# Graph attention on one core: sums of two more edge steps per block move from VectorE to TensorE and ScalarE

## The chip, the cores and the metric

The kernel runs on one core of a Trainium2 chip. The metric is the device time of one execution in microseconds (us), the median of several runs. The engines are named as the profile names them: PE (TensorE, with PEld for its weight loads and PEq for its sequencer, which issues for both), DVE (VectorE), ACT (ScalarE), POOL (GpSimd) and SP (SyncE).

## The reference

One layer of a graph transformer over 6250 nodes of width 256, 8 heads, and 106250 edges sorted by destination:

```python
Q, K, V = h @ Wq, h @ Wk, h @ Wv              # each as (n, H, HD)
score = einsum('ehd,ehd->eh', K[src], Q[dst]) / sqrt(HD) + edge_bias
m = segment_max(score, dst)
ex = exp(score - m[dst])
attn = ex / segment_sum(ex, dst)[dst]
out = segment_sum(attn[:, :, None] * V[src], dst) @ Wp + bp
h1 = layer_norm(h + out, ln1_g, ln1_b)
y = layer_norm(h1 + gelu(h1 @ W1 + b1) @ W2 + b2, ln2_g, ln2_b)
return layernorm(x + y)
```

## The kernel before

The kernel has four stages: tables and projections (keys with values go to DRAM, queries stay in SBUF), the **edge loop**, a merge of nodes that were cut by a step's border, and a loop over 50 tiles of 125 nodes. The change is in the edge loop, which takes the time from about 233 to 1566 us of the span.

The edge loop works on 880 steps of 128 edges in 110 blocks of 8 steps. Each engine runs its own program in a fixed order, written out by hand as `slot(b, ...)`; a hardware loop holds three slots (36 turns, and two blocks behind it), and the engines meet in counting semaphores alone. In the slot of block b the engines already work on the scores of b+1 and the queries of b+2:

- POOL gathers the keys and values of a block by 8 indirect DMAs (L523) once `kv_free` says that a block's buffer is free, which DVE does behind `weigh(6)`.
- PE `pick_q` (L649) picks the query rows of two steps by one-hot matmuls, from a tile whose number it reads into a register first (`load_tiles`, L636, two numbers). DVE multiplies them with the keys (`multiply`, L879), reduces (`reduce`, L885) and finishes the scores (`finish_score`, L893). PE turns the scores (`turn_score`, L658), DVE scans for the maxima of the segments (`scan_forward` L901, `scan_back` L910), PE turns those back (`turn_max`, L685), DVE subtracts (`subtract_max`, L915) and ACT takes the exponential (L795).
- DVE `weigh` (L925) multiplies two steps' values by their probabilities into one half of `xw`, and PE `sums(b, j)` (L696) adds the edges of each of two steps up by destination, into one of four PSUM tiles `o_ps`.
- The sums of a step are then added to the tile of `t_acc` (in SBUF) that the step belongs to. Of steps 0 to 5 DVE does it, `accumulate(j)` (L937). Of steps 6 and 7 PE adds the old tile in PSUM by a matmul with an identity, `add_sums` (L705), and ACT writes the whole back, `put_sums` (L814). `BY_PE = 6` is the first step that goes the second way. The additions of all steps are in one order: `acc_done` counts them, and each waits for the one before.
- ACT copies four rows of every step's sums (`copy_cut`, L809, behind the addition of the step, and counted by `cut_copied`), and makes the one-hot tables from PE's `hot_rows` and `hot_mod` (L667, L677; ACT L783).
- The tile numbers are read by each engine at its slot's start or soon after it: PE by L636, ACT by L821, DVE by L947.

Of the kernel before, what the change touches and what calls it, by code (L numbers as in the profile page):

```python
# [29 lines left out]
STEPS = E_TILES + T_TILES - 1  # L30
BLK = 8
BLOCKS = STEPS // BLK
BY_PE = 6
RING = 3
CT = 7
TAB = CT * P
# [365 lines left out]
def edge_loop(nc, dram, sbuf):  # L402
# [5 lines left out]
    with ExitStack() as ctx:  # L408
# [221 lines left out]
        def _(pe):  # L630
            pe.wait_ge(consts, 5)

            def load_tiles(turn, q, pair):
                pe.wait_ge(tiles_in[q], 16 * turn + 16)
                pe.sem_inc(pe_go, 1)
                return nc.values_load_multi_w_load_instructions(  # L636
                    tiles[0:1, q, 2 * pair:2 * pair + 2], engines=[PE], min_val=0, max_val=T_TILES - 1,
                    skip_runtime_bounds_check_because="a count of at most T_TILES - 1 comparisons")[1]
# [21 lines left out]
            def hot_rows(b, turn, q, half, n):  # L660

                if half == 0:

                    pe.wait_ge(row_in[q], 16 * turn + 16)

                pe.wait_ge(hot_used, n + 1)
                nc.tensor.matmul(hot_ps[:], grid[ROW_AT, :], rowf[q][:, half * 512:(half + 1) * 512],  # L667
                                 start=True, stop=True).then_inc(hot_made, 1)
# [18 lines left out]
            def sums(b, j, more):  # L687

                if j % 4 == 0:

                    pe.wait_ge(hot_used, 4 * b + (6 + j // 2 if more else 5 + j // 4))
                pe.wait_ge(x_ready, BLK // 2 * b + j // 2 + 1)
                for j in (j, j + 1):

                    pe.wait_ge(cut_copied, BLK * b + j + 1)
                    last = nc.tensor.matmul(o_ps[j % 4][:, 0:XC], sum_w[:, j * P:(j + 1) * P], xw[:, j % 4, :],  # L696
                                            start=True, stop=j < BY_PE)
                    if j < BY_PE:
                        last.then_inc(summed, 1)
# [8 lines left out]
            def slot(b, turn, q, more, more2, more3):  # L708
                q1, q2 = (q + 1) % RING, (q + 2) % RING
                t1, t2 = turn + 1 if q >= 2 else turn, turn + 1 if q >= 1 else turn  # L710
                n = 4 * b + 7
                tile0 = load_tiles(turn, q, BY_PE // 2)
                if more3:
                    hot_rows(b + 2, t2, q2, 1, n)
                sums(b, 0, more)
                if more:
                    pick_q(b + 1, q1, 3, load_tiles(t1, q1, 3))
                sums(b, 2, more)
                if more2:
                    pick_q(b + 2, q2, 0, load_tiles(t2, q2, 0))  # L720
                sums(b, 4, more)
                if more:
                    hot_mod(t1, q1, 0, n + (1 if more3 else 0))
                    turn_score(b + 1, q1)
                if more2:
                    pick_q(b + 2, q2, 1, load_tiles(t2, q2, 1))
                if more3:
                    hot_rows(b + 3, turn + 1, q, 0, n + 2)
                sums(b, 6, more)
                if more:  # L730
                    turn_max(b + 1)
                    hot_mod(t1, q1, 1, n + (3 if more3 else 1))
                add_sums(b, tile0, 6)
                if more2:
                    pick_q(b + 2, q2, 2, load_tiles(t2, q2, 2))
                add_sums(b, tile0, 7)
# [32 lines left out]
        @block.scalar  # L769
        def _(act):  # L770
            act.sem_inc(cut_copied, 4)
            act.sem_inc(hot_used, 1)
            for half in range(2):
                act.sem_inc(cut_stored[half], 16)
            act.wait_ge(consts, 5)
            act.wait_ge(grid_in, 32)
            for at in (64, 32):
                nc.scalar.activation(grid[at:at + KN, :], grid_f[at:at + KN, :], ACT.Copy).then_inc(grid_ready, 1)

            def hot(dst, n):  # L780

                act.wait_ge(hot_made, n + 1)
                nc.scalar.activation(dst, hot_ps[:], ACT.Relu, scale=-1.0, bias=one[:]).then_inc(hot_used, 1)  # L783

            def hot_rows(q, half, n):

                hot(pick_t[:, q, half * 512:(half + 1) * 512], n)

            def hot_mod(half, n):

                hot(sum_w[:, half * 512:(half + 1) * 512], n)

            def exponential(b):
                act.wait_ge(diff_ready, b + 1)
                nc.scalar.activation(prob[:], diff[:], ACT.Exp).then_inc(prob_ready, 1)  # L795

            def keep_max(b):

                act.wait_ge(max_ready, b + 1)
                nc.scalar.activation(kept[:, :, bass.ds(b, 1)], seg_max[:, 0:P:P - 1].unsqueeze(2),  # L800
                                     ACT.Copy).then_inc(max_kept, 1)

            def copy_cut(b, j):

                act.wait_ge(acc_done, BLK * b + j + 1 + 1)
                if j % 4 == 0:

                    act.wait_ge(cut_stored[j // 4], 16 * b + 16)
                nc.scalar.activation(lanes[96:P, j, :], o_ps[j % 4][96:P, 0:XC], ACT.Copy).then_inc(cut_copied, 1)  # L809

            def put_sums(b, j, tile):

                act.wait_ge(summed, BLK * b + j + 1 + 4)
                nc.scalar.activation(t_acc[:, bass.ds(tile[j - BY_PE], 1), :], o_ps[j % 4][:, 0:XC].unsqueeze(1),  # L814
                                     ACT.Copy).then_inc(acc_done, 1)

            def slot(b, turn, q, more, more3):
                n = 4 * b + 7
                act.wait_ge(tiles_in[q], 16 * turn + 16)
                act.sem_inc(act_go, 1)  # L820
                tile = nc.values_load_multi_w_load_instructions(  # L821
                    tiles[0:1, q, BY_PE:BLK], engines=[mybir.EngineType.Activation], min_val=0, max_val=T_TILES - 1,
                    skip_runtime_bounds_check_because="a count of at most T_TILES - 1 comparisons")[1]
                if more3:
                    hot_rows((q + 2) % RING, 1, n)
                copy_cut(b, 0)
                copy_cut(b, 1)
                copy_cut(b, 2)
                if more:
                    hot_mod(0, n + (1 if more3 else 0))  # L830
                copy_cut(b, 3)
                if more3:
                    hot_rows(q, 0, n + 2)
                copy_cut(b, 4)
                copy_cut(b, 5)
                if more:
                    exponential(b + 1)
                    keep_max(b + 1)
                put_sums(b, 6, tile)
                if more:  # L840
                    hot_mod(1, n + (3 if more3 else 1))
                copy_cut(b, 6)
                put_sums(b, 7, tile)
                copy_cut(b, 7)

            for n in range(5):
                hot_rows(n // 2, n % 2, n)
            for half in range(2):
                hot_mod(half, 5 + half)
            exponential(0)  # L850
            keep_max(0)
            with act.Fori(0, TURNS) as k:
                for q in range(RING):
                    slot(RING * k + q, k, q, True, True)
            for b in range(RING * TURNS, BLOCKS):
                slot(b, TURNS, b % RING, b + 1 < BLOCKS, False)

            act.wait_ge(kept_turned, 1)
            act.wait_ge(x_ready, BLK // 2 * BLOCKS)
            nc.scalar.activation(diff[0:BLOCKS, :], turn_ps[0:BLOCKS, 0:L], ACT.Copy)  # L860
            nc.scalar.activation(prob[0:BLOCKS, :], turn_ps[0:BLOCKS, L:2 * L], ACT.Copy)
            act.drain().then_inc(kept_copied, 1)

        @block.vector
        def _(dve):
# [51 lines left out]
            def slot(b, turn, q, more, more2):  # L917
# [14 lines left out]
                def accumulate(j):  # L932
                    dve.wait_ge(summed, BLK * b + j + 1 + 4)

                    dve.wait_ge(acc_done, BLK * b + j + 1)
                    at = t_acc[:, bass.ds(tile[j], 1), :]
                    V.tensor_tensor(at, at, o_ps[j % 4][:, 0:XC].unsqueeze(1), ALU.add).then_inc(acc_done, 1)  # L937
# [23 lines left out]
                    finish_score(b + 1, t1, q1)  # L961
                accumulate(3)
                weigh(6)
                accumulate(4)

                dve.wait_ge(x_ready, BLK // 2 * b + BLK // 2)
                dve.sem_inc(kv_free, 1)
                if more:
                    scan_forward(b + 1, t1, q1)
                accumulate(5)  # L970
                if more:
                    scan_back(b + 1, q1, True)
                if more2:

# [764 lines left out]
```

## Time and profile before

| what | value |
|---|---|
| median of 3 runs | 2102.26 us (2099.06 to 2102.95) |
| the profiled execution | 2107.97 us, of which its span from first to last instruction 2106.2 us |
| busy share of the span | PE 87%, PEld 58%, DVE 78%, ACT 50%, POOL 54% |
| granted clock of TensorE, mean | 0.944 of 2.4 GHz; 0.99 from 400 to 1550 us |

The shares are means over all stages. A PE end is modelled, since matmuls are pipelined, so what PE costs is read from one start to the next. Work that an engine's sequencer does itself (a tile number into a register, a wait) is in no busy time.

### The profile page before, as it was taken

The numbers are of one execution on the slowest core, as the hardware profiler recorded it, in microseconds if no ns is written. First come the engines' busy times: TensorE is split into PE (matmuls) and PEld (weight loads), VectorE is DVE, ScalarE is ACT, GpSimd is POOL, SyncE is SP. The second block draws the span as 40 slices with busy tenths as digits, with TensorE's granted clock in tenths as the row PEclk, the third lists the DMA queues.
The fourth block names the chain that finished last, engine by engine and source line by source line (L and its number), as shares of the span: only waits on it lengthen the run. The fifth ranks groups of instructions, "written<-read, shape, count | busy, mean of one in ns | idle before, by whom it ended". The sixth has DMA issues, their size and how long they took to land. (4 is left out here: it accounts for less than half of the span.)

```text
span 2106.2 us, 49129 instructions
## 1 busy us (share of the span) xinstructions
PE 1824.1 (87%) x9975; PEld 1214.5 (58%) x9975; DVE 1645.8 (78%) x3672; ACT 1060.2 (50%) x2573; POOL 1147.5 (54%) x1260
## 2 busy tenths in 40 slices
PE   7668599999999999999999999999974299999998
PEld 2226355555555555555555555555542299999997
DVE  2403588899899899899899899899866288888886
ACT  2224355555555555555555555555542155555554
POOL 6200456666666666666666666666621255555554
PEclk9878799999999999999999999999985599999999
DMA  4554556666666666666666666666634311111110
GB/s 163 140 126 142 144 163 185 188 183 188 188 174 191 179 191 185 181 190 185 178 186 188 178 186 189 179 188 187 177 103 126 118 38 47 49 44 44 47 49 23
DMA packets 165791, 305.88 MB, mean 145 GB/s; under 512 B 58580, under 2 KB 95270, under 8 KB 165765
## 3 DMA queue, kind: packets, MB, share of 16 engines
q0 software_dynamic: 72432, 238.98, 40.1%
q1 hardware_dynamic: 91733, 64.38, 10.9%
q10 hardware_dynamic: 1600, 2.23, 0.3%
q8 instruction: 10, 0.16, 0.0%
q14 instruction: 16, 0.13, 0.0%
HBM read 273.42 MB, written 32.08 MB: 145 GB/s over the span
## 5 line engine op out<-in xcount | busy, mean ns | idle before, releaser
L523 POOL DMA_INDIRECT b_kv<-d_kv,b_idx x880 | 848.3, 964 | 465.1 <-issue 254.4
L696 PE MATMUL b_o_ps<-b_xw,b_sum_w 128*128 128x264 f32 x1760 | 516.3, 417 | 25.7 <-ACT b_lanes L809 19.2
L809 ACT ACTIVATE b_lanes<-b_o_ps 32x264 f32<-32x264 f32 x880 | 325.1, 381 | 325.9 <-DVE t_acc L937 309.7
L649 PE MATMUL b_q_ps<-q_parts,b_pick_t 128*128 x2640 | 403.2, 283 | 51.8 <-issue 37.6
L649 PEld LDWEIGHTS b_q_ps<-q_parts,b_pick_t 128*128 128x128 bf16 x2640 | 256.6, 97 | 243.5 <-issue 167.8
L879 DVE TENSOR_TENSOR b_prod<-b_kv,b_q_ps 128x512 f32<-128x512 f32 x440 | 299.9, 682 | 123.8 <-DMA b_kv<-d_kv,b_idx 86.4
L696 PEld LDWEIGHTS b_o_ps<-b_xw,b_sum_w 128*128 128x128 f32 x1760 | 303.9, 192 | 135.7 <-issue 48.5
L925 DVE TENSOR_TENSOR b_xw<-b_kv,b_prob 128x528 f32<-128x528 f32 x440 | 312.8, 711 | 1.7 <-PE b_o_ps L705 1.1
L885 DVE TENSOR_REDUCE b_score<-b_prod 128x16 f32<-128x512 f32 x440 | 299.3, 680 | 3.9
L937 DVE TENSOR_TENSOR t_acc<-t_acc,b_o_ps 128x264 f32 x660 | 276.7, 419 | 9.5 <-PE b_o_ps L696 0.8
L783 ACT ACTIVATE b_pick_t<-b_hot_ps,b_one 128x512 bf16<-128x512 f32 x221 | 151.8, 687 | 132.3 <-PE b_hot_ps L667 110.4
L1481 PE MATMUL n_up_ps<-n_h_t,w_W 128*128 128x125 f32 x1600 | 192.5, 279 | 0.5 <-ACT n_h_t L1525 0.5
L1481 PEld LDWEIGHTS n_up_ps<-n_h_t,w_W 128*128 128x128 f32 x1600 | 183.9, 193 | 2.6 <-ACT n_h_t L1525 0.7
L783 ACT ACTIVATE b_sum_w<-b_hot_ps,b_one 128x512 f32<-128x512 f32 x220 | 150.5, 684 | 43.1 <-PE b_hot_ps L677 43.1
L1412 POOL TENSOR_TENSOR n_rstd<-n_mv,n_power 125x1 f32<-125x1 f32 x150 | 94.4, 638 | 142.7 <-DVE n_mv L1591 142.7
L1533 ACT ACTIVATE n_act_t<-n_up_ps,w_b 128x125 f32<-128x125 f32 x400 | 113.0, 367 | 98.6 <-PE n_up_ps L1481 98.4
L705 PE MATMUL b_o_ps<-t_acc,b_keep_t 128*128 x440 | 157.3, 439 | 2.0 <-ACT t_acc L814 1.3
L233 PE MATMUL a_kv_ps<-a_wkv,a_xc 128*125 128x512 f32 x200 | 104.6, 681 | 49.4 <-DMA a_xc<-in_xT 26.6
L667 PE MATMUL b_hot_ps<-b_lanes,b_grid 5*128 5x512 bf16 x221 | 86.0, 389 | 42.5 <-issue 23.6
L233 PEld LDWEIGHTS a_kv_ps<-a_wkv,a_xc 128*125 128x125 f32 x200 | 41.3, 214 | 113.0 <-issue 60.5
L814 ACT ACTIVATE t_acc<-b_o_ps 128x264 f32 x220 | 85.8, 390 | 36.9 <-PE b_o_ps L705 33.1
L386 DVE TENSOR_TENSOR a_kvst<-a_q_ps,q_parts 128x512 f32<-128x512 f32 x15 | 10.3, 691 | 107.3 <-DMA d_kv<-a_kvst 98.5
(214 smaller groups left out, 2137.5 us busy)
## 6 DMA issues: line engine op xcount, KB each, us to landing
b_kv<-d_kv,b_idx POOLq DMA_INDIRECT x880
d_kv<-a_kvst SPq DMA_DIRECT2D x50, 253.9 KB
a_xc<-in_xT SPq DMA_DIRECT2D x20, 628.0 KB, 9.6
d_t<-t_acc SPq DMA_DIRECT2D x1, 6445.3 KB
n_t_in<-d_t SPq DMA_DIRECT2D x50, 128.9 KB
n_x_in<-in_x SPq DMA_DIRECT2D x50, 125.0 KB
out<-n_res SPq DMA_DIRECT2D x50, 125.0 KB
b_lanes<-d_nq SPq DMA_DIRECT2D x111, 32.2 KB
```

The lines of the kernel that those rows point to most:

```text
L233: last = nc.tensor.matmul(kv_ps[m % 2][0:NT, :], xc[:, n, c, NT * i:NT * i + NT], wkv[:, c, :], start=(c == 0), stop=(c == 1))
L523: nc.gpsimd.indirect_dma_start(out=kv[:, q * BLK + j, :], out_offset=None, in_=dram["kv"], in_offset=bass.IndirectOffsetOnAxis(ap=idx[:, q ...
L649: last = nc.tensor.matmul(q_ps[pair % 2][:, j % 2, :], pick_t[:, q, j * P:(j + 1) * P], q_parts[:, bass.ds(tile[j % 2], 1), part * DIM:(pa ...
L696: last = nc.tensor.matmul(o_ps[j % 4][:, 0:XC], sum_w[:, j * P:(j + 1) * P], xw[:, j % 4, :], start=True, stop=j < BY_PE)
L705: nc.tensor.matmul(o_ps[j % 4][:, 0:XC], keep_t[:], t_acc[:, bass.ds(tile[j - BY_PE], 1), :], start=False, stop=True).then_inc(summed, 1)
L783: nc.scalar.activation(dst, hot_ps[:], ACT.Relu, scale=-1.0, bias=one[:]).then_inc(hot_used, 1)
L809: nc.scalar.activation(lanes[96:P, j, :], o_ps[j % 4][96:P, 0:XC], ACT.Copy).then_inc(cut_copied, 1)
L879: V.tensor_tensor(prod[:, pair % 2], kv[:, q * BLK + 2 * pair:q * BLK + 2 * pair + 2, 0:DIM], q_ps[pair % 2][:], ALU.mult).then_inc(prod_d ...
L885: V.tensor_reduce(score[:, q, 2 * H * pair:2 * H * (pair + 1)], prod[:, pair % 2].rearrange("p s (h d) -> p (s h) d", d=HD), axis=AX.X, op ...
L925: ins = V.tensor_tensor(xw[:, j % 4:j % 4 + 2, :].rearrange("p s (h c) -> p s h c", c=HC), kv[:, q * BLK + j:q * BLK + j + 2, DIM:KVC].rea ...
L937: V.tensor_tensor(at, at, o_ps[j % 4][:, 0:XC].unsqueeze(1), ALU.add).then_inc(acc_done, 1)
L1481: ins = nc.tensor.matmul(up_ps[half][:, m, 0:NT], w1[:, c, f * P:(f + 1) * P], h1_t[:, c, :], start=(c == 0), stop=(c == KC - 1))
```

## The change

`BY_PE` becomes 4. So steps 4 and 5 go the way of 6 and 7. DVE loses `accumulate(4)` and `accumulate(5)`, and reads four tile numbers instead of six. PE gets `add_sums(b, tile0, 4)` between `hot_rows` and `sums(b, 6)`, and `add_sums(b, tile0, 5)` behind `sums(b, 6)`, ahead of `turn_max`; at the slot's start it reads the four tile numbers by two loads of two. ACT gets `put_sums` of 4 and 5, each ahead of the `copy_cut` of its step, and reads four numbers by one load. `sums` counts `summed` for steps under 4 alone, and `add_sums` for the others.

```diff
-BY_PE = 6
+BY_PE = 4
...
-                tile0 = load_tiles(turn, q, BY_PE // 2)
+                tile0 = load_tiles(turn, q, 2) + load_tiles(turn, q, 3)
...
                 if more3:
                     hot_rows(b + 3, turn + 1, q, 0, n + 2)
+                add_sums(b, tile0, 4)
                 sums(b, 6, more)
+                add_sums(b, tile0, 5)
                 if more:
                     turn_max(b + 1)
                     hot_mod(t1, q1, 1, n + (3 if more3 else 1))
...
                 if more3:
                     hot_rows(q, 0, n + 2)
+                put_sums(b, 4, tile)
                 copy_cut(b, 4)
+                put_sums(b, 5, tile)
                 copy_cut(b, 5)
...
                 weigh(6)
-                accumulate(4)
 
                 dve.wait_ge(x_ready, BLK // 2 * b + BLK // 2)
                 dve.sem_inc(kv_free, 1)
                 if more:
                     scan_forward(b + 1, t1, q1)
-                accumulate(5)
-                if more:
                     scan_back(b + 1, q1, True)
```

On PE, in the middle of a slot, between `hot_rows` (L667) and `turn_max` (L685), L696 is `sums(b, 6)` and L705 is `add_sums`. An ISA row computes an address, and of L705 it is also the one that waits for `acc_done`. The difference of the two programs there:

```order
 L667 MATMUL b_hot_ps<-b_lanes,b_grid 128x512
+L705 ISA
+L705 MATMUL b_o_ps<-t_acc,b_keep_t 128x264
-L695 REGISTER_ALU
-L696 MATMUL b_o_ps<-b_xw,b_sum_w 128x264
-L695 REGISTER_ALU
-L696 MATMUL b_o_ps<-b_xw,b_sum_w 128x264
+L695 REGISTER_ALU
+L696 MATMUL b_o_ps<-b_xw,b_sum_w 128x264
+L695 REGISTER_ALU
+L696 MATMUL b_o_ps<-b_xw,b_sum_w 128x264
+L705 ISA
+L705 MATMUL b_o_ps<-t_acc,b_keep_t 128x264
```

One addition now stands ahead of `sums(b, 6)` and one between it and `turn_max`.

On PE at the border of two slots, `add_sums(b, tile0, 7)` (L705) ends one, and the next begins with `load_tiles` (L636) and `hot_rows` (L667):

```order
 L705 ISA
 L705 MATMUL b_o_ps<-t_acc,b_keep_t 128x264
-L636 TENSOR_LOAD b_tiles
+L636 TENSOR_LOAD b_tiles x2
 L666 REGISTER_ALU
 L667 MATMUL b_hot_ps<-b_lanes,b_grid 128x512
```

A second load of tile numbers stands between them. On DVE, from `weigh(6)` (L925) to `multiply(b+2, 0)` (L879), the program before is:

```order
L925 TENSOR_TENSOR b_xw<-b_kv,b_prob 128x528
L933 REGISTER_ALU
L937 ISA
L937 TENSOR_TENSOR t_acc<-t_acc,b_o_ps 128x264
L966 ISA
L900 REGISTER_ALU
L901 SCALAR_TENSOR_TENSOR b_lanes<-b_lanes,b_turn_ps 64x128
L933 REGISTER_ALU
L937 ISA
L937 TENSOR_TENSOR t_acc<-t_acc,b_o_ps 128x264
L910 SCALAR_TENSOR_TENSOR b_lanes<-b_lanes 64x128
```

and the program of the change, whose lines are numbered four higher here:

```order
L929 TENSOR_TENSOR b_xw<-b_kv,b_prob 128x528
L969 ISA
L904 REGISTER_ALU
L905 SCALAR_TENSOR_TENSOR b_lanes<-b_lanes,b_turn_ps 64x128
L914 SCALAR_TENSOR_TENSOR b_lanes<-b_lanes 64x128
```

The two additions are gone, and the second scan stands right behind the first.

## Rows read from the trace of the kernel before

**Rows 1.** The page: span; engines' busy us, share of the span, instructions.
```profile
span 2106.2 us, 49129 instructions
...
PE 1824.1 (87%) x9975; PEld 1214.5 (58%) x9975; DVE 1645.8 (78%) x3672; ACT 1060.2 (50%) x2573; POOL 1147.5 (54%) x1260
```

**Rows 2.** Busy time of each engine in one stretch (columns: stretch, us, engines).
```profile
400.00:1550.00 1150.00, 1059.69 (x5401) 630.13 (x5401) 1024.47 (x2121) 648.69 (x1545) 740.63 (x768) 0.99 0.66 184
```

**Rows 3.** Tile loads by line, 400 to 1550 us: ns min/median/max, first and last start.
```profile
L821 ACTq TENSOR_LOAD <-b_tiles x96: 479/485/508, 405.8 to 1539.1; - x96
...
L636 PEldq TENSOR_LOAD <-b_tiles x481: 529/536/565, 402.2 to 1547.8; - x161
```

**Rows 4.** PE's timeline, a block that ends a loop turn (start us, us).
```profile
1000.50 1.15 PE L696 MATMUL b_o_ps<-b_xw,b_sum_w 128*128 128x264 f32 x4 [0.59 <-ACT b_lanes L809]
...
1005.82 0.30 PE L658 MATMUL b_turn_ps<-b_ident,b_score 128*64 128x128 f32 x1
1006.46 0.91 PE L649 MATMUL b_q_ps<-q_parts,b_pick_t 128*128 x6 [0.34 <-issue]
...
1007.62 1.16 PE L696 MATMUL b_o_ps<-b_xw,b_sum_w 128*128 128x264 f32 x4
1008.70 0.28 PE L685 MATMUL b_turn_ps<-b_ident,b_lanes 64*128 64x64 f32 x1
...
1009.23 0.71 PE L705 MATMUL b_o_ps<-t_acc,b_keep_t 128*128 x2
1009.78 0.82 PE L649 MATMUL b_q_ps<-q_parts,b_pick_t 128*128 x6
1010.61 0.71 PE L705 MATMUL b_o_ps<-t_acc,b_keep_t 128*128 x2
1011.94 0.38 PE L667 MATMUL b_hot_ps<-b_lanes,b_grid 5*128 5x512 bf16 x1 [0.63 <-issue]
1012.26 1.16 PE L696 MATMUL b_o_ps<-b_xw,b_sum_w 128*128 128x264 f32 x4
```

**Rows 5.** PE's timeline, end of the next block, inside a loop turn.
```profile
1022.39 0.71 PE L705 MATMUL b_o_ps<-t_acc,b_keep_t 128*128 x2
1023.25 0.38 PE L667 MATMUL b_hot_ps<-b_lanes,b_grid 5*128 5x512 bf16 x1
1023.69 1.15 PE L696 MATMUL b_o_ps<-b_xw,b_sum_w 128*128 128x264 f32 x4
```

**Rows 6.** DVE's timeline in the block of rows 4.
```profile
1005.11 0.22 DVE L893 SCALAR_TENSOR_TENSOR b_score<-b_score,b_bias 128x64 f32<-128x64 f32 x1
...
1006.37 0.42 DVE L937 TENSOR_TENSOR t_acc<-t_acc,b_o_ps 128x264 f32 x1
1006.71 0.41 DVE L901 TENSOR_TENSOR_SCAN b_lanes<-b_lanes,b_turn_ps 64x128 f32<-64x128 f32 x1
1007.04 0.40 DVE L937 TENSOR_TENSOR t_acc<-t_acc,b_o_ps 128x264 f32 x1
1007.36 0.41 DVE L910 TENSOR_TENSOR_SCAN b_lanes<-b_lanes 64x128 f32<-64x128 f32 x1
1007.91 0.69 DVE L879 TENSOR_TENSOR b_prod<-b_kv,b_q_ps 128x512 f32<-128x512 f32 x1
1009.02 0.22 DVE L915 TENSOR_TENSOR b_diff<-b_score,b_turn_ps 128x64 f32<-128x64 f32 x1 [0.41 <-PE b_turn_ps L685]
```

**Rows 7.** ACT's timeline in the same block.
```profile
1007.72 0.69 ACT L783 ACTIVATE b_pick_t<-b_hot_ps,b_one 128x512 bf16<-128x512 f32 x1 [0.70 <-PE b_hot_ps L667]
...
1010.08 0.39 ACT L814 ACTIVATE t_acc<-b_o_ps 128x264 f32 x1 [0.45 <-PE b_o_ps L705]
```

**Rows 8.** DVE's waits, 400 to 1550 us: us in total, times, longest.
```profile
DVE b_prod L879 <- DMA b_kv<-d_kv,b_idx: 69.7, 78, 2.8
DVE b_prod L879 <- PE b_q_ps L649: 23.5, 59, 1.6
```

## The prediction

> **What bounds the kernel now.** I read the page first [rows 1]: the span is 2106.2 us, 1.8 us less than the profiled execution's own time of 2107.97 us. By busy shares DVE (78%) looks tighter than PE's weight loads (58%), and the change takes work from DVE. But shares are means over four stages, so next comes one stretch of the edge loop [rows 2]: DVE works 1024.47 of 1150 us (89%), and PE 1059.69 (92%). Both are near full, and PE's clock is granted at 0.99, so at its upper level of 2.4 GHz. The loads of tile numbers give the pace [rows 3]: ACT has one a block, and 96 of them start from 405.8 to 1539.1 us, so a block takes 1133.3/95 = 11.93 us. PE has five a block, 0.536 us each in the median, in which its sequencer does nothing else.
>
> Which of the two engines sets the block shows in PE's timeline from start to start [rows 4]. From one `sums(b, 0)` to the next there are 12.26 - 0.50 = 11.76 us in a block that ends a loop turn, and 23.69 - 12.26 = 11.43 us in the next, which doesn't [rows 4, 5]. One block in three ends a turn: 11.54 us in the mean. The rest up to 11.93 is mostly the gather: DVE waited 69.7 us in 96 blocks (0.7 each) for keys and values that had not landed, and 23.5 us (0.24) for PE's queries [rows 8].
>
> In the 11.54 us PE has nearly no idle time of its own. DVE's scores (5.11 + 0.22 = 5.33) release `turn_score` at 5.82; from there PE runs tile load, `pick_q`, `hot_rows` and `sums(b, 6)` in a row up to `turn_max` at 8.70 [rows 4], and DVE stands 0.41 us for its result before `subtract_max` at 9.02 [rows 6]. Behind it PE goes on through both `add_sums`, a tile load, `hot_rows` and the next `sums(b, 0)`, from which DVE gets its next queries and sums. So the cycle runs through PE, with DVE close behind it.
>
> **The change on DVE.** It loses two additions. The first is worth 6.71 - 6.37 = 0.34 us. The second lies between two scans, of which the second needs the first: they now start 7.36 - 6.71 = 0.65 apart, and the first takes 0.41; with nothing between I take 0.44. That is 0.21 more, 0.55 us a block [rows 6]. It moves `scan_back` and `multiply(b+2, 0)` forward, but `subtract_max` stands behind them and waits for PE's `turn_max` already now. So the gain goes into that wait, and I count it as nothing. DVE's shorter tile load lies beside its own reduce.
>
> **The change on PE**, in order; these are the terms of the sum.
> 1. `add_sums` of step 4: from one addition's start to the next matmul is 9.78 - 9.23 = **0.55 us** [rows 4]. Its own wait, for `accumulate(3)`, was over before `weigh(6)` began. It stands on the path from scores to `turn_max`.
> 2. `add_sums` of step 5, and what it does to that of 6. Now there are 9.23 - 7.62 = 1.61 us from `sums(b, 6)` to the addition of step 6. In the change, `sums` takes 8.70 - 7.62 = 1.08; then comes the addition of 5, and that of 6 must wait until ACT has written 5 back. The trace has this loop: the addition of 6 starts at 9.23, ACT's write-back starts at 10.08 and takes 0.39 [rows 7], the addition of 7 starts at 10.61, 1.38 us behind the first [rows 4]. `turn_max` and `hot_mod` fill only part of it. So 1.08 + 1.38 = 2.46, and **0.85 us** more. The write-back of 4 should cost nothing: ACT's `hot_rows` copy ends at 7.72 + 0.69 = 8.41 in the old order [rows 7], near the addition's end, and PE then still has `sums(b, 6)` to do. If this cover went, the addition of 5 would wait for it.
> 3. From the addition of 6 to that of 7. Now 1.38 us, with the tile load of `pick_q(b+2, 2)` done ahead, beside `turn_max`. In the change the sequencer stands at the address of the addition of 6 (the instruction that waits for ACT), so this load starts behind it. A passage of addition, tile load, next matmul takes 23.25 - 22.39 = 0.86 [rows 5], `pick_q` 10.61 - 9.78 = 0.83 [rows 4]: 1.69, so **0.31 us** more. ACT's write-back of 6, now needed for the addition of 7 after at least 1.38, is hidden by it.
> 4. The second tile load at the slot's start. No row shows two loads in a row on PE. Below, it costs 0 if the sequencer overlaps the two; above, 0.86, the whole passage with one load [rows 5]. The load itself is 0.536 [rows 3], and a semaphore step stands before each; I take **0.65 us**, since the row nearest to it, the stretch before `hot_rows`, shows PE idle for 0.63 behind one load [rows 4]. Nothing hides it: the passage is already the sequencer's.
>
> Sum: 0.55 + 0.85 + 0.31 + 0.65 = 2.36 us a block, which makes 11.54 + 2.36 = **13.90 us** against 11.93, so 1.97 more. The gather's waits don't come on top: DVE would stand about 0.41 + 0.55 + 1.10 = 2.1 us at `subtract_max`, and a gather that is late by 0.7 us only takes part of that wait. Over 109 of the 110 blocks (the last two have fewer steps): 215 us. 2107.97 + 215 = 2323 us for an execution like the profiled one; the median of the runs is 5.7 us lower: **2317 us**.
>
> On ACT, two more write-backs of 0.39 us and a longer tile load fall into idle time (it works 648.69 of 1150 us [rows 2]). SP's `store_cut` comes later with ACT's copies, and has the next block's copies to be done by. No DMA is added.
>
> **One rule that speaks against this.** PE's matmul row is 92% busy but its weight loads 630.13/1150 = 55%, and DVE 89% [rows 2]. The Trainium skill (Perfetto Trace Analysis, section Identifying the Most-Contended Engine) says not to judge TensorE by matmul busy time but by its weight loads and its arithmetic, and to relieve first the engine with the highest occupancy. By that DVE is the bound here and PE has room, and the change would be the faster rival below, 2042 us. The timeline is why I give it little: PE's free time lies in tile loads and waits of an ordered program, where nothing can be put.
>
> **Rivals.**
> - *Faster: DVE is the bound.* For it speak DVE's 89% and the nearly gapless DVE rows. Then a block loses 0.55 us, 110 blocks 60: 2042 us. It needs that PE takes 2.36 us more without passing DVE's pace, and PE's matmuls are idle for only (1150 - 1059.69)/96 = 0.94 us a block. It decides the sign if the four terms stay under 11.93 - 11.54 = 0.39 us, less than one addition. Chance 0.06.
> - *No change: the gather sets the block.* Its waits are the longest of DVE [rows 8], and PE's extra work might fill them. They are 0.7 us against 2.36. About 2102 us, chance 0.03.
> - *Only the matmuls count*: both additions at 0.55, loads and ACT's loop hidden. 11.54 + 1.10 = 12.64, so 0.71 x 109 = 77 us: 2180 us. Against it speaks that ACT's loop of 1.38 us stands in the trace now. Chance 0.08.
> - *The second tile load is free*: 0.65 x 109 = 71 us less, 2246 us. Chance 0.12.
> - *More waits*: if ACT's write-backs of 4 and 5 queue behind its other copies, each passage of 1.38 grows, by up to the 0.69 of one such copy: 75 us more, 2392 us. Chance 0.06.
> - My sum: 0.65.
>
> **How the numbers follow.** The range from 2240 to 2380 us holds my sum, with its terms off by a quarter upwards, and the free load; it leaves out the faster and the unchanged case, the matmuls alone, and most of the last rival, some 0.2 in all. Faster by over 0.2% (about what a measurement of this kernel can tell from no change) 0.06, within it 0.03, slower 0.91.
>
> **What would show it.** ACT's tile loads 13.9 us apart. Six tile loads a block on PE, the second pair 0.65 us apart. From the addition of step 5 to that of 6 1.38 us, and 6 to 7 1.69. DVE idle about 2 us before `subtract_max`, with PE's transposed maxima as releaser, and its gather waits almost gone. PE's clock as now. I am wrong if `turn_max` comes no later against the scores than now, if a block on PE takes under 12 us, or if DVE's stretches from `weigh(0)` to the scores shrink by more than what is lost behind them.

## The result, and the profile after

The changed kernel takes 2307.69 us (median of 4 runs, 2304.14 to 2309.91) against 2100.66 us before: a ratio of 1.0984, with an interval from 1.0964 to 1.1004. It is 207 us slower; 2317 us were forecast, in a range from 2240 to 2380.

First one stretch of the edge loop, as in [rows 2]:

```profile
450.00:1700.00 1250.00, 1082.43 (x5458) 652.85 (x5456) 921.47 (x1820) 692.39 (x1637) 709.30 (x728) 0.99 0.58 160
```

DVE falls from 89% to 74% of the stretch (921.47 of 1250), and PE, the engine with more to do, from 92% to 87%. So nothing became fuller; the engines wait more. PE's granted clock is 0.99 as before. The pace is read from the tile loads, as in [rows 3] (number of loads, ns min/median/max, first and last start):

```profile
L823 ACTq TENSOR_LOAD <-b_tiles x91: 303/309/323, 458.7 to 1695.9; - x91
L636 PEldq TENSOR_LOAD <-b_tiles x546: 529/543/568, 450.9 to 1698.6; - x182
```

ACT's loads give 1237.2/90 = 13.75 us a block, where it was 11.93. PE now has six loads a block, each as long as before. (ACT's one load of four numbers takes 0.309 us, where its load of two took 0.485. That comes back below.)

Where the time lies shows in PE's timeline of one block inside a loop turn, to be held against [rows 4] and [rows 5]:

```profile
1007.22 0.71 PE L705 MATMUL b_o_ps<-t_acc,b_keep_t 128*128 x2
1009.33 0.38 PE L667 MATMUL b_hot_ps<-b_lanes,b_grid 5*128 5x512 bf16 x1 [1.40 <-issue]
1009.64 1.16 PE L696 MATMUL b_o_ps<-b_xw,b_sum_w 128*128 128x264 f32 x4
...
1015.08 0.30 PE L658 MATMUL b_turn_ps<-b_ident,b_score 128*64 128x128 f32 x1
...
1016.76 0.71 PE L705 MATMUL b_o_ps<-t_acc,b_keep_t 128*128 x2
1017.31 1.05 PE L696 MATMUL b_o_ps<-b_xw,b_sum_w 128*128 128x264 f32 x4
1018.20 0.64 PE L705 MATMUL b_o_ps<-t_acc,b_keep_t 128*128 x2
1018.77 0.27 PE L685 MATMUL b_turn_ps<-b_ident,b_lanes 64*128 64x64 f32 x1
...
1019.51 0.71 PE L705 MATMUL b_o_ps<-t_acc,b_keep_t 128*128 x2
1020.48 0.93 PE L649 MATMUL b_q_ps<-q_parts,b_pick_t 128*128 x6 [0.27 <-issue]
1021.26 0.71 PE L705 MATMUL b_o_ps<-t_acc,b_keep_t 128*128 x2
1022.91 0.38 PE L667 MATMUL b_hot_ps<-b_lanes,b_grid 5*128 5x512 bf16 x1 [0.94 <-issue]
1023.22 1.16 PE L696 MATMUL b_o_ps<-b_xw,b_sum_w 128*128 128x264 f32 x4
```

From one `sums(b, 0)` to the next: 23.22 - 9.64 = 13.58 us, 2.15 more than the 11.43 of the like block before. The four pieces: addition of 4, 17.31 - 16.76 = 0.55; `sums(b, 6)` to the addition of 6, 19.51 - 17.31 = 2.20 where it was 1.61; addition of 6 to that of 7, 1.75 where it was 1.38; from there to the next `sums`, 1.96 where it was 23.69 - 22.39 = 1.30 [rows 5]. That is 0.55 + 0.59 + 0.37 + 0.66 = 2.17. At a turn's end the last piece is 9.64 - 7.22 = 2.42, where it was 1.65. With one block in three ending a turn that makes 13.58 + 0.46/3 = 13.73 us in the mean, so PE's order accounts for nearly all of the 13.75.

DVE in the same block, against [rows 6]:

```profile
1014.90 0.70 DVE L929 TENSOR_TENSOR b_xw<-b_kv,b_prob 128x528 f32<-128x528 f32 x1
1015.85 0.41 DVE L905 TENSOR_TENSOR_SCAN b_lanes<-b_lanes,b_turn_ps 64x128 f32<-64x128 f32 x1 [0.24 <-DVE b_xw L929]
1016.29 0.42 DVE L914 TENSOR_TENSOR_SCAN b_lanes<-b_lanes 64x128 f32<-64x128 f32 x1
1016.63 0.66 DVE L883 TENSOR_TENSOR b_prod<-b_kv,b_q_ps 128x512 f32<-128x512 f32 x1
1019.09 0.22 DVE L919 TENSOR_TENSOR b_diff<-b_score,b_turn_ps 128x64 f32<-128x64 f32 x1 [1.80 <-PE b_turn_ps L685]
```

DVE stands 1.80 us before `subtract_max`. Its waits over 450 to 1700 us, 91 blocks, against [rows 8] (us in total, times, longest):

```profile
DVE b_diff L919 <- PE b_turn_ps L685: 160.3, 91, 1.8
DVE b_prod L883 <- PE b_q_ps L649: 68.5, 91, 1.6
DVE b_prod L883 <- DMA b_kv<-d_kv,b_idx: 3.0, 6, 0.7
```

PE ends its waits in every block now, and the gather, which had 69.7 us, has 3.0. In the kernel before DVE waited for the maxima in only 40 of the 96 blocks from 400 to 1550 us; the block of [rows 6] is one of them:

```profile
DVE b_diff L915 <- PE b_turn_ps L685: 16.3, 40, 0.7
```

### The profile page after: what moved, and what is told of

Read it like the earlier page. It is cut to its first block and busy times, and to the rows that moved or that the text cites. A ratio compares the mean times of both kernels' runs of the same rounds, so it can differ in the third digit from the quotient of the medians.

```text
span 2308.2 us, 50121 instructions
## 1 busy us (share of the span) xinstructions
PE 1932.2 (84%) x10415; PEld 1290.2 (56%) x10415; DVE 1591.0 (69%) x3452; ACT 1157.0 (50%) x2793; POOL 1156.8 (50%) x1260
## 5 line engine op out<-in xcount | busy, mean ns | idle before, releaser
L523 POOL DMA_INDIRECT b_kv<-d_kv,b_idx x880 | 857.2, 974 | 653.7 <-DVEq L970 402.1
L811 ACT ACTIVATE b_lanes<-b_o_ps 32x264 f32<-32x264 f32 x880 | 336.6, 383 | 369.9 <-DVE t_acc L941 354.1
L696 PE MATMUL b_o_ps<-b_xw,b_sum_w 128*128 128x264 f32 x1760 | 505.0, 410 | 2.6 <-DVE b_xw L929 2.1
L649 PE MATMUL b_q_ps<-q_parts,b_pick_t 128*128 x2640 | 410.1, 285 | 74.5 <-issue 55.1
L696 PEld LDWEIGHTS b_o_ps<-b_xw,b_sum_w 128*128 128x128 f32 x1760 | 312.7, 193 | 88.9 <-issue 28.6
L705 PE MATMUL b_o_ps<-t_acc,b_keep_t 128*128 x880 | 304.8, 428 | 17.0 <-ACT t_acc L816 2.0
L941 DVE TENSOR_TENSOR t_acc<-t_acc,b_o_ps 128x264 f32 x440 | 187.3, 426 | 83.4 <-PE b_o_ps L696 74.4
L816 ACT ACTIVATE t_acc<-b_o_ps 128x264 f32 x440 | 171.7, 390 | 130.3 <-PE b_o_ps L705 124.8
L667 PE MATMUL b_hot_ps<-b_lanes,b_grid 5*128 5x512 bf16 x221 | 85.9, 389 | 127.4 <-issue 117.5
L705 PEld LDWEIGHTS b_o_ps<-t_acc,b_keep_t 128*128 128x128 f32 x880 | 131.0, 188 | 84.9 <-issue 81.2
L919 DVE TENSOR_TENSOR b_diff<-b_score,b_turn_ps 128x64 f32<-128x64 f32 x110 | 24.4, 222 | 192.1 <-PE b_turn_ps L685 192.1
```

Source lines behind the costliest of these rows:

```text
L523: nc.gpsimd.indirect_dma_start(out=kv[:, q * BLK + j, :], out_offset=None, in_=dram["kv"], in_offset=bass.IndirectOffsetOnAxis(ap=idx[:, q ...
L649: last = nc.tensor.matmul(q_ps[pair % 2][:, j % 2, :], pick_t[:, q, j * P:(j + 1) * P], q_parts[:, bass.ds(tile[j % 2], 1), part * DIM:(pa ...
L705: nc.tensor.matmul(o_ps[j % 4][:, 0:XC], keep_t[:], t_acc[:, bass.ds(tile[j - BY_PE], 1), :], start=False, stop=True).then_inc(summed, 1)
```

## The experiments

The theory: a block of the changed kernel takes as long as PE needs to go through its program in order, tile loads and waits for ACT included; DVE's relief is worth nothing. The rivals: DVE's wait for the maxima is the cost; ACT's write-backs set the block; or each step that moves costs the same. Ratios are to the kernel before on the same chip.

**The second load away.** One load of four numbers on PE instead of two of two:

```diff
-                tile0 = load_tiles(turn, q, 2) + load_tiles(turn, q, 3)
+                tile0 = load_four(turn, q, 4)
```

> The changed kernel, with the four tile numbers at a slot's start read by one load on PE. Theory (a block's time runs through PE's program in its order, and what the sequencer does between two slots is paid in full): one load less, 1.96 us instead of now from the last addition to the next sums goes back by 0.65 to 0.76, times 109: 70 to 85 us less than the changed kernel's 2308, so 2223 to 2238; less still if a load of four numbers is shorter than one of two, as ACT's are (0.309 against 0.485 us). Rival (ACT's write-backs or DVE set the block, and PE's second load only takes place in their shadow): 2308, no change. Second rival (a load costs by the numbers it reads): 2308 too, with one load of about 1.1 us in the trace.

Measured: 2196.76 us, ratio 1.0448 [1.0432, 1.0464]. That is 5.4% of the kernel before, some 110 us, won back of the 207. The load and the passage in this run:

```profile
L643 PEldq TENSOR_LOAD <-b_tiles x90: 336/337/351, 461.7 to 1599.9; - x90
```
```profile
1011.15 0.71 PE L712 MATMUL b_o_ps<-t_acc,b_keep_t 128*128 x2
1011.81 0.38 PE L674 MATMUL b_hot_ps<-b_lanes,b_grid 5*128 5x512 bf16 x1
1012.16 1.15 PE L703 MATMUL b_o_ps<-b_xw,b_sum_w 128*128 128x264 f32 x4
```

The passage is 1.01 us instead of 1.96. Both rivals of this run fall: the time changes, and the one load doesn't take 1.1 us. It is more than one load's worth, since the load of four is also shorter than one of two (0.337 against 0.543 us).

**A load that went missing.** The kernel before, with a second tile load whose numbers nobody uses:

```diff
-                tile0 = load_tiles(turn, q, BY_PE // 2)
+                load_tiles(turn, q, 2)
+                tile0 = load_tiles(turn, q, 3)
```

> The kernel before, with a second tile load at the slot's start on PE whose numbers nobody uses. Theory: the cycle through PE of 11.54 us grows by 0.65 to 0.76 to 12.2 or 12.3, against the 11.93 that the gather's waits make now: 0.26 to 0.37 us a block, 28 to 40 us, so about 2130 to 2140; up to 2180 if the gather's waits come on top. Rival (PE has room, DVE sets the pace): 2101.

Measured: 2107.26 us, ratio 1.0016 [1.0002, 1.003]. It says nothing on the load: the unused load isn't in the program that was built, and the trace has five loads a block as before. What stays of it is the semaphore step that stood ahead of the load: the trace has 49239 instructions instead of 49129, and the 110 more are semaphore instructions of PE's sequencer, one a block. So the run prices that step alone, at 0.3% or less.

**The second load alone, with its number used.**

```diff
-                tile0 = load_tiles(turn, q, BY_PE // 2)
+                tile0 = load_tiles(turn, q, 3)[:1] + load_tiles(turn, q, 3)[1:]
```

> The kernel before, with PE's two tile numbers of a slot's start read by two loads, one number used of each: the second load alone, and this time its number is used. Theory (PE's cycle of 11.54 us is paid in full, and the gather's waits of 11.93 cover what is between): with 0.65 to 0.76 us for the load 0.26 to 0.37 us a block, 28 to 40 us, so about 2130 to 2144. Rival (the gather alone sets the kernel before, PE has room for a load): 2104.

Measured: 2164.98 us, ratio 1.0281 [1.0257, 1.0304], 59 us more. The direction is the theory's, the size is beyond it.

```profile
1013.21 0.71 PE L705 MATMUL b_o_ps<-t_acc,b_keep_t 128*128 x2
1014.80 0.38 PE L667 MATMUL b_hot_ps<-b_lanes,b_grid 5*128 5x512 bf16 x1 [0.89 <-issue]
1015.12 1.16 PE L696 MATMUL b_o_ps<-b_xw,b_sum_w 128*128 128x264 f32 x4
```

The passage is 1.91 us instead of 1.30, as much as in the changed kernel, and a block inside a turn takes 12.06 us (1003.06 to 1015.12), 0.63 more than 11.43. But the mean, from ACT's loads, is 12.46 us, where two of 12.06 and one with a turn's end, 0.33 longer as before, make some 12.17. DVE still waits 25.8 us for the gather between 450 and 1600 us, and PE's clock is granted at 0.97 in the mean from 450 to 1500 us instead of 0.99. The trace tells the blocks apart, timed from one tile load of DVE to the next between 450 and 1500 us. The 66 blocks in which the clock stayed at its upper level take 12.19 us in the mean, against 11.80 for such blocks of the kernel before: 0.39 more, near the expected 0.26 to 0.37. The other 17, in which it fell, take 13.48. So the excess over the theory lies in blocks with a lowered clock.

**The gain alone.** The kernel before without DVE's additions of steps 4 and 5:

```diff
-                accumulate(4)
+                leave_out(4)
...
-                accumulate(5)
+                leave_out(5)
```

`leave_out` keeps an addition's waits and its count and leaves out the addition itself.

> The kernel before without the additions of steps 4 and 5 on DVE (they are left out of the computation; their counts are kept): the change's gain alone, with none of its costs. Theory: DVE is freed 0.55 us a block and spends it waiting for PE, so nothing to 15 us less than 2101. Rival (DVE is the bound): 60 us less, 2041.

Measured: 2109.41 us, ratio 1.0033 [1.0015, 1.0051]. No gain. Where DVE's time went, from 400 to 1550 us:

```profile
DVE b_prod L879 <- DMA b_kv<-d_kv,b_idx: 102.6, 90, 2.9
DVE b_lanes L901 <- DVE b_xw L925: 23.3, 97, 0.2
DVE b_diff L915 <- PE b_turn_ps L685: 16.2, 41, 0.9
```

The gather's waits grew from 69.7 to 102.6 us, 0.34 a block, and the first scan now waits 0.24 us in each block for DVE's own `weigh(6)`: the count for `kv_free` waits for it, and the addition of 4 had covered that. The wait for the maxima is what it was (16.3 us before). So by the starts of the scans the relief is worth 0.2 us a block rather than 0.55, and the gather's waits take all of it. They can: POOL starts a block's gather 0.87 us behind the end of `weigh(6)`, in the median of this run and of the kernel before alike, where it waits for that, and both additions stand behind `weigh(6)` and ahead of the multiplication that needs the keys. Leaving them out starts no gather sooner. POOL itself waits for that release in 90 blocks here, and in 88 in the kernel before:

```profile
POOL b_kv L523 <- DVEq L967: 183.5, 88, 4.9
```

**One step instead of two.** BY_PE = 5:

```diff
-BY_PE = 4
+BY_PE = 5
...
-                tile0 = load_tiles(turn, q, 2) + load_tiles(turn, q, 3)
+                tile0 = load_tiles(turn, q, 2)[1:] + load_tiles(turn, q, 3)
...
-                add_sums(b, tile0, 4)
...
-                put_sums(b, 4, tile)
...
+                accumulate(4)
```

`accumulate(4)` stands on DVE behind `weigh(6)` again.

> BY_PE = 5: step 4 stays on DVE, step 5 goes to PE and ACT, PE still reads its numbers by two loads. Theory: of the changed kernel's terms only that of the first addition (0.55 us) goes away, and the wait for ACT's write-back, the tile load behind it and the second load stay: 0.55 x 109 = 60 us less than 2308, so 2248. Rival (each step that moves costs the same): half of the 207 us, 2204.

Measured: 2269.38 us, ratio 1.079 [1.0766, 1.0814], 41 us less than the change. The first moved step brings four fifths of the loss, so the cost isn't per step, as the theory has it; but 60 us were expected. A block inside a turn is 13.06 us (1004.29 to 1017.35), 0.52 less than the changed kernel's 13.58, as expected. The mean is 13.48, with PE's clock at 0.98: 0.27 less. What is missing lies in blocks with a lowered clock: from 450 to 1500 us 14 of 77 blocks have one and take 14.68 us in the mean. The other 63 take 13.22, against 13.70 for such blocks of the changed kernel, so 0.48 less of the expected 0.55.

**The tile load behind ACT's wait.**

```diff
+                if more2:
+                    tile2 = load_tiles(t2, q2, 2)
                 add_sums(b, tile0, 6)
                 if more2:
-                    pick_q(b + 2, q2, 2, load_tiles(t2, q2, 2))
+                    pick_q(b + 2, q2, 2, tile2)
```

> The changed kernel, with PE's tile load for the third pair of queries issued ahead of the addition of step 6 instead of behind it. Theory: from the addition of 6 to that of 7 goes back from 1.74 us to ACT's loop of 1.3 to 1.4; 0.35 us a block, 38 us less than 2308, so 2270. Rival (ACT's write-back of step 6 sets this passage): 2308.

Measured: 2275.09 us, ratio 1.0796 [1.077, 1.0822], some 40 us less than the change. The three starts:

```profile
1006.83 0.71 PE L705 MATMUL b_o_ps<-t_acc,b_keep_t 128*128 x2
1007.37 0.82 PE L649 MATMUL b_q_ps<-q_parts,b_pick_t 128*128 x6
1008.19 0.71 PE L705 MATMUL b_o_ps<-t_acc,b_keep_t 128*128 x2
```

The passage is 1.36 us again, as before the change. The load's place is the cause.

**DVE's wait shortened.**

```diff
                 sums(b, 6, more)
+                if more:
+                    turn_max(b + 1)
                 add_sums(b, tile0, 5)
                 if more:
-                    turn_max(b + 1)
                     hot_mod(t1, q1, 1, n + (3 if more3 else 1))
```

> The changed kernel, with turn_max ahead of the addition of step 5, so that DVE gets its maxima 0.55 us earlier, while PE's work stays the same. Theory (PE's own order sets the block, and DVE's wait of 1.76 us before subtract_max is only its idle time): no gain, 2308, or up to 25 us more, since turn_max no longer fills part of the wait between the additions of 5 and 6. Rival (DVE's wait for the maxima is what the change costs): 0.55 us a block, 60 us less, 2248.

Measured: 2369.79 us, ratio 1.1245 [1.122, 1.1271], 2.4% slower than the change by the ratios. The rival falls: DVE's wait for the maxima is shorter, 102.1 us in 80 blocks from 450 to 1600 us, 1.28 a block where it was 1.76, and the kernel is slower. It costs more than the theory's 25 us, in two parts. The passage from `sums(b, 6)` to the addition of 6 grew to 19.96 - 17.40 = 2.56 us, 0.36 more:

```profile
1017.40 1.05 PE L696 MATMUL b_o_ps<-b_xw,b_sum_w 128*128 128x264 f32 x4
1018.39 0.27 PE L685 MATMUL b_turn_ps<-b_ident,b_lanes 64*128 64x64 f32 x1
...
1019.96 0.71 PE L705 MATMUL b_o_ps<-t_acc,b_keep_t 128*128 x2 [0.34 <-ACT t_acc L817]
```

The other part lies in blocks with a lowered clock. The granted clock is the last column but two, here in two stretches of 3 us, with PE's timeline there:

```profile
889.00:892.00 3.00, 2.16 (x10) 1.17 (x10) 2.39 (x5) 2.36 (x7) 2.08 (x4) 1.00 0.73 211
892.00:895.00 3.00, 2.56 (x7) 1.61 (x8) 1.39 (x3) 1.39 (x4) 2.39 (x3) 0.65 0.72 211
```
```profile
892.44 0.38 PE L667 MATMUL b_hot_ps<-b_lanes,b_grid 5*128 5x512 bf16 x1 [0.94 <-issue]
892.77 2.03 PE L696 MATMUL b_o_ps<-b_xw,b_sum_w 128*128 128x264 f32 x4
```

PE stood idle for 0.94 us and then ran partly at the lower level of 1.2 GHz; the same `sums` that takes 1.16 us took 2.03. In the mean from 450 to 1500 us the clock is 0.97 here and 0.99 in the changed kernel, which has the same idle time between slots, but less of it elsewhere. The 51 of 72 blocks without a lowered clock take 14.00 us in the mean, 0.30 more than such blocks of the changed kernel; the 21 with one take 15.29.

**Both repairs.** One load of four, and the early load:

> The changed kernel with both repairs at once: one load of four at the slot's start, and the tile load of the third pair of queries ahead of the addition of step 6. Theory (the terms of PE's order add up): 111 and 33 us less than 2308, so 2164, and what is left over the kernel before is the two additions with their wait for ACT. Rival (one repair takes the other's gain, since ACT's write-backs set the block from there on): 2197.

Measured: 2167.6 us, ratio 1.0288 [1.0266, 1.0311]. The terms add up. What is left over the kernel before is 62 us, 0.57 a block.

**PE's loads made cheap in the kernel before.** A load of four for two pairs of queries, and the slot's own numbers read in mid-slot:

```diff
-                tile0 = load_tiles(turn, q, BY_PE // 2)
...
-                    pick_q(b + 2, q2, 0, load_tiles(t2, q2, 0))
+                    tile1 = load_four(t2, q2, 0)
+                    pick_q(b + 2, q2, 0, tile1[:2])
...
                     hot_mod(t1, q1, 0, n + (1 if more3 else 0))
+                tile0 = load_tiles(turn, q, 3)
+                if more:
                     turn_score(b + 1, q1)
...
-                    pick_q(b + 2, q2, 1, load_tiles(t2, q2, 1))
+                    pick_q(b + 2, q2, 1, tile1[2:])
```

> The kernel before with cheaper tile numbers on PE: one load of four for the first two pairs of queries, and the slot's own two numbers read in the middle of the slot, where the sequencer waits for the scores, and not between two slots (SP refills the numbers at the slot's end). Theory: PE's cycle gets some 0.7 us shorter, but the gather's waits on DVE grow instead, as they did when DVE was freed: 0 to 25 us less than 2104. Rival (PE alone sets the kernel before): 0.7 x 109, 75 us less, 2029.

Measured: 2119.42 us, ratio 1.0066 [1.0045, 1.0088]: 0.7% slower, for a reason of its own. The edit also moves SP's refill of the numbers to the slot's end, and PE waited for it (from 450 to 1500 us):

```profile
PE b_q_ps L654 <- DMA b_tiles<-d_tile: 78.3, 66, 1.6
```

With the refill behind the copy of step 5:

> As the run with fewer loads on the kernel before (one load of four for two pairs of queries, the slot's own numbers read in mid-slot), but SP refills the numbers behind the copy of step 5 and not at the slot's end, so that PE doesn't stand for them. Theory: PE's cycle is some 0.7 us shorter, but DVE's work and the gather's waits keep a block near 11.8: 2080 to 2106. Rival (PE alone sets the kernel before): 2030.

Measured: 2098.61 us, ratio 0.9965 [0.995, 0.9981]: 0.35% faster than the kernel before, the fastest that computes everything. And with DVE's two additions left out as well:

> The kernel with fewer loads (PE freed), and on DVE the additions of steps 4 and 5 left out of the computation (DVE freed too). If the gather is what holds the kernel before once one of the two engines is relieved: no more than 15 us under the 2099 of fewer loads alone, and DVE's waits for keys and values grow by some 0.4 us a block. Rival (PE and DVE hold each other, the gather only fills what is idle): with both relieved 0.55 us a block, 60 us less, about 2040.

Measured: 2094.07 us, ratio 0.9955 [0.9938, 0.9972]. DVE's waits from 400 to 1550 us, PE freed alone and both freed:

```profile
DVE b_prod L888 <- DMA b_kv<-d_kv,b_idx: 81.7, 71, 3.0
DVE b_diff L924 <- PE b_turn_ps L692: 2.0, 6, 0.6
```
```profile
DVE b_prod L888 <- DMA b_kv<-d_kv,b_idx: 98.6, 82, 3.3
```

The wait for PE's maxima is gone, and the gather's waits rise by 16.9 us in 96 blocks, 0.18 each: what the additions are worth, by the scans above, not the 0.55 that I gave the rival. So its price was too high, but 0.2 x 109 = 22 us would still have shown: the two ratios differ by 0.001, some 2 us, and their intervals overlap. Relieving PE, DVE or both leaves the kernel before within 0.5% of where it is. From the end of `weigh(6)`, which frees a buffer, to the first multiplication with the keys gathered into it there are 13.9 us in the mean in the kernel before, and 14.1, 14.0 and 13.9 with DVE, PE and both relieved. So what is left is the way from DVE's release through POOL's gather back to DVE. That it holds the kernel before is read from these waits; no run made it shorter.

**The other direction.** BY_PE = 8, all additions on DVE:

```diff
-BY_PE = 6
+BY_PE = 8
...
+                accumulate(6)
                 if more:
                     subtract_max(b + 1, q1)
+                accumulate(7)
```

DVE's two new additions stand around `subtract_max`, and PE and ACT read no numbers at the slot's start.

> The other direction: BY_PE = 8, all eight additions on DVE, none on PE, and no tile numbers read at the slot's start by PE and ACT. Theory (DVE stands close behind PE in the kernel before): DVE has 0.34 us more to do per addition, and PE's relief of over 2 us doesn't count any more: a block of 11.9 to 12.2, 2104 to 2140. Rival (PE alone sets the kernel before): a gain of over 1 us a block, below 2000.

Measured: 2213.44 us, ratio 1.0509 [1.0484, 1.0533]. Slower, as the theory has it, but by 108 us instead of at most 40. PE's clock again:

```profile
1002.00:1005.00 3.00, 1.34 (x6) 0.79 (x6) 2.96 (x6) 1.61 (x4) 2.39 (x3) 1.00 0.73 194
1005.00:1008.00 3.00, 3.00 (x12) 2.08 (x11) 2.25 (x5) 0.38 (x1) 2.10 (x3) 0.52 0.84 209
```
```profile
1004.32 1.37 PE L696 MATMUL b_o_ps<-b_xw,b_sum_w 128*128 128x264 f32 x4 [1.61 <-DVE b_xw L915]
1005.48 1.48 PE L649 MATMUL b_q_ps<-q_parts,b_pick_t 128*128 x6
```

PE waits 1.61 us for DVE, and then goes on at 0.52 of its clock: its next `pick_q` takes 1.48 us instead of 0.90, and DVE waits 0.75 us for these queries (80.8 us from 450 to 1500 us). The mean clock from 450 to 1500 us is 0.87. The clock fell in 69 of the 81 blocks there, and these take 13.06 us in the mean; the 12 others take 12.04, inside the 11.9 to 12.2 of the theory. So most of the loss lies in blocks with a lowered clock, as an estimate: such a block also has PE's wait ahead of the fall. Six was a better place of the border than four, five and eight in these kernels.

## Why the prediction came out as it did, point by point

- *The cycle runs through PE.* For the changed kernel the runs show it: PE's own loads are worth 110 and 40 us, and earlier maxima for DVE nothing. For the kernel before it was too strong. A shorter PE cycle gains only 0.35%, and the gather's waits on DVE rise from 69.7 to 81.7 us.
- *DVE's relief counts as nothing.* Right in the sum. Its size was not 0.55: from `weigh(6)` to the first scan there are 15.85 - 14.90 = 0.95 us, and in the block of [rows 6] there were 6.71 - 5.76 = 0.95 too, so the first addition's 0.34 only covered the wait for `weigh(6)`. The second step, 0.44 between the scans, came as forecast. In the change the time goes into the wait for `turn_max` (160.3/91 = 1.76 us; 2.1 were forecast); taken alone, it goes into the gather's. So the step that the gain goes into the wait for `turn_max` held for the change and missed for the kernel before, where that wait stood in 40 of 96 blocks alone. The start of `weigh(6)` in the block of [rows 6]:

```profile
1005.76 0.70 DVE L925 TENSOR_TENSOR b_xw<-b_kv,b_prob 128x528 f32<-128x528 f32 x1
```

- *Addition of 4:* 0.55 forecast, 0.55 measured. `turn_max` comes 18.77 - 15.08 = 3.69 us behind `turn_score`, where it was 8.70 - 5.82 = 2.88.
- *Addition of 5 and ACT's loop:* the term that was mis-sized, 0.85 forecast and 0.59 measured. `sums(b, 6)` gives way to a following addition after 0.89 us and not 1.08, which was read to `turn_max`, and the loop takes 1.31 and not 1.38. The write-back of 4 cost nothing, as forecast: the addition of 5 starts as soon as `sums(b, 6)` gives way.
- *Addition of 6 to 7:* 0.31 forecast, 0.37 measured, and its cause, the load behind the wait, is shown by the early load.
- *Second load:* 0.65 forecast, 0.66 measured inside a turn and 0.77 at its end. Nothing hides it. That the size fits so closely is luck in part: no row showed two loads in a row, and it was taken from a neighbouring idle stretch, between bounds of 0 and 0.86.
- *The sum:* 13.90 us a block forecast, 13.75 measured, and 2317 us against 2308. The mis-sized term is -0.26 of the difference, the two others +0.06 and +0.05, so the errors cancel in part. The 0.15 us left over would make 16 us in 109 blocks. The time is only 9 us under the forecast; most of that gap is scatter, as the profiled execution stood 7.3 us above the median in the kernel before and 2.2 in the change. So the number fits better than the terms do, by luck.
- *The rule against it.* The Trainium skill (Perfetto Trace Analysis, section Identifying the Most-Contended Engine) sends one to the engine with the highest occupancy, and TensorE's weight loads were at 55% against DVE's 89%. Here relieving DVE alone gained nothing. Much of the time that the change cost is in no engine's busy time: the two repairs of PE's tile loads alone won back 140 of the 207 us.

## What to carry to other kernels

Before work is moved to an engine that runs a fixed program, read its timeline from start to start, and count what its sequencer must do for the new work: here a second load of two numbers cost more than an addition, and with one load of four in place of both, half of the loss was gone. Where an addition waits for another engine, a load that stands behind it in the program can no longer run ahead, so issue loads in front of such a wait; here that was worth 40 us. And a relieved engine gains only until the next wait: its old work may have covered one.

## What the runs showed of the hardware that was not expected

A load of tile numbers into registers isn't simply longer for more numbers. ACT took 0.485 us for two, 0.704 for three (BY_PE = 5) and 0.309 for four; PE 0.536 for two and 0.337 for four; DVE 0.809 for six, 0.589 for five and 0.344 for four. It isn't where a load begins: PE's load of four took 0.337 from the fifth number on and 0.343 from the first on (in the run with fewer loads), and its loads of two took 0.529 to 0.565 in the kernel before, at every pair. Why four are quickest stays open. The load of three:

```profile
L822 ACTq TENSOR_LOAD <-b_tiles x78: 695/704/745, 461.6 to 1499.5; - x78
```

And TensorE's clock fell to its lower level inside the loop behind idle times of 0.94 and 1.61 us, but not behind each such time: the changed kernel and the run with earlier maxima both have 0.94 us between slots and 1.4 at a turn's end, and from 450 to 1500 us the clock fell 4 times in the one and 21 times in the other. The lowest mean, 0.87, had the run with all additions on DVE, in which PE waits for DVE in most blocks, for at most 1.9 us. The blocks from 450 to 1500 us, timed from one tile load of DVE to the next and parted by whether the clock fell inside them:

| run | clock at its upper level throughout: blocks, mean us | clock lowered in part: blocks, mean us |
|---|---|---|
| before | 81, 11.80 | 6, 13.29 |
| the change | 71, 13.70 | 4, 14.63 |
| BY_PE = 5 | 63, 13.22 | 14, 14.68 |
| two loads used | 66, 12.19 | 17, 13.48 |
| early load | 61, 13.29 | 16, 14.47 |
| earlier maxima | 51, 14.00 | 21, 15.29 |
| all on DVE | 12, 12.04 | 69, 13.06 |

Taken by the blocks without a fall, the four runs that came out slower than expected (BY_PE = 5, two loads used, earlier maxima, all on DVE) come within 0.1 us a block of what was expected of them. No run tried the clock by itself, and a block with a fall also has the wait ahead of it, so that the falls account for all of the rest is an estimate from this table.
